# Attention's weighted sum of values as three passes of split operands, with its loop over key heads written out

## What was changed

The values of a key head are loaded in two parts. The first three key tiles are split into `val_hi` (ScalarE) and `val_lo` (GpSimd); the fourth stays float32. The turned probabilities are split in the same way: ScalarE copies each turned tile to `probT_hi`, VectorE subtracts that from PSUM to `probT_lo`, and of the last tile the diagonal block is kept as float32. The weighted sum takes three passes over 512, 384 and 256 columns and one float32 matmul over the last 128. The hardware loop over key heads becomes a Python loop. Other lines move the raw value weights to other buffers and adapt the counts of semaphores. The core of the diff:

```diff
-            with engine.Fori(0, NKV - 1) as j:
+            for j in range(NKV - 1):
                 body(j, False)
...
+                def split_val_lo(j, b):
+                    pool.wait_ge(val_hi_done, j * BATCH + b + 1)
+                    pool.tensor_tensor(val_lo[:, b, :, :], val_raw[:, :, :], f32(val_hi[:, b, :, :]), ALU.subtract)\
+                        .then_inc(val_lo_done, 1)
...
+                def split_val_hi(j, b):
+                    act.wait_ge(val_loaded[b], j * 32 + 32)
+                    act.activation(val_hi[:, b, :, :], val_raw[:, :, :], ACT.Copy).then_inc(val_hi_done, 1)
...
-                    def turn(i):
-
-                        s = s_index(i, QT - 1)
+                    def turn(i, q):
+
+                        s = s_index(i, q)
+                        bank = ps_t[s % 2]
                         act.wait_ge(t_done, j * NS + s + 1 + AHEAD)
-                        act.activation(probT[:, i % 2, 0:QT, (QT - 1) * P:QT * P],
-                                       ps_t[s % 2][:, :].rearrange("p (k n) -> p k n", k=QT), ACT.Copy)\
-                           .then_inc(pt_act, 1)
+                        if q == KF:
+                            act.activation(probT_end[:, i % 2, :], bank[:, KF * P:QT * P], ACT.Copy).then_inc(pt_hi, 1)
+                        act.activation(turned_to(probT_hi, i, q), turned_from(bank, q), ACT.Copy).then_inc(pt_hi, 1)
...
                     for i in range(SLOTS):
                         exp_of(i, 0)
+                        if i >= 1:
+                            turn(i - 1, 0)
                         exp_of(i, 1)
+                        if i >= 1:
+                            turn(i - 1, 1)
                         hi_of(i, 0)
...
                         exp_of(i, 2)
                         if i >= 1:
-                            turn(i - 1)
+                            turn(i - 1, 2)
...
                         exp_of(i, 3)
+                        if i >= 1:
+                            turn(i - 1, 3)
                         hi_of(i, 1)
                         if i >= 1:
                             out_hi(i - 1)
...
                     def turn(i, q):
                         s = s_index(i, q)
-                        dve.wait_ge(t_done, j * NS + s + 1 + AHEAD)
-                        dve.tensor_copy(probT[:, i % 2, 0:q + 1, q * P:(q + 1) * P],
-                                        ps_t[s % 2][:, 0:(q + 1) * P].rearrange("p (k n) -> p k n", k=q + 1))\
-                           .then_inc(pt_dve, 1)
+                        dve.wait_ge(pt_hi, j * (SLOTS * (QT + 1)) + i * (QT + 1) + q + 1 + q // KF + AHEAD)
+                        dve.tensor_tensor(turned_to(probT_lo, i, q), turned_from(ps_t[s % 2], q),
+                                          f32(turned_to(probT_hi, i, q)), ALU.subtract).then_inc(pt_lo, 1)
...
                         for q in range(QT):
                             score_bias(i, q)
-                            if i >= 1 and q < QT - 1:
+                            if i >= 1:
                                 turn(i - 1, q)
                             if q >= 1:
                                 over_sum(i, q - 1)
...
-                        for k in range(QT):
-                            mm = pe.matmul(ps_o[:, k * P:SEQ], val[:, b, k, :], probT[:, i % 2, k, k * P:SEQ],
-                                           start=k == 0, stop=k == QT - 1)
-                        mm.then_inc(o_done, 1)
+                        for k in range(KF):
+                            hi, lo = [x[:, i % 2, 4 * k:KF * k + QT, :].rearrange("p q n -> p (q n)") for x in (probT_hi, probT_lo)]
+                            mm3(pe, ps_o[:, k * P:SEQ], val_hi[:, b, k, :], val_lo[:, b, k, :], hi, lo, k == 0, False)
+                        pe.matmul(ps_o[:, KF * P:SEQ], val_end[:, b, :], probT_end[:, i % 2, :], start=False, stop=True)\
+                          .then_inc(o_done, 1)
```

More of the change, by code:

```diff
@@ L379, in attention_phase @@
         k_lo = p.sb("k_lo", [P, BATCH, SEQ], F32R)
-        val = p.sb("val", [P, BATCH, QT, HD])
+        KF = QT - 1
+        val_raw = p.sb("val_raw", [P, KF, HD])
+        val_hi = p.sb("val_hi", [P, BATCH, KF, HD], F32R)
+        val_lo = p.sb("val_lo", [P, BATCH, KF, HD], F32R)
+        val_end = p.sb("val_end", [P, BATCH, HD])
         dist_sb = p.sb("dist", [P, SEQ])
@@ L383, in attention_phase @@
         prob = p.sb("prob", [P, QT, SEQ])
-        probT = p.sb("probT", [P, 2, QT, SEQ])
+        probT_hi = p.sb("probT_hi", [P, 2, KF * KF + 1, P], F32R)
+        probT_lo = p.sb("probT_lo", [P, 2, KF * KF + 1, P], F32R)
+        probT_end = p.sb("probT_end", [P, 2, P])
         att_hi = p.sb("att_hi", [P, BATCH, GH, SEQ], F32R)
@@ L394, in attention_phase @@
         val_dram = nc.dram_tensor("val_scratch", [NKV, P, TT, HD], F32, kind="Internal").ap()
-        wv_raw = probT[:, :, :, :].rearrange("p a k n -> p (a k) n").rearrange("p (v c) n -> p v c n", v=VB)
+        wv_raw = [x[:, :] for x in norm.m.delta + norm.m.xn + norm.m.spare] \
+            + [x[:, :, :].rearrange("p k n -> p (k n)") for x in head.w_raw]
         wv_hi = att_hi[:, :, :, :].rearrange("p v c n -> p v c n")
@@ L406, in attention_phase @@
         val_loaded = [p.sem(f"val_loaded{b}") for b in range(BATCH)]
+        val_hi_done = p.sem("val_hi_done")
+        val_lo_done = p.sem("val_lo_done")
         x_loaded = [p.sem(f"x_loaded{k}") for k in range(2)]
@@ L427, in attention_phase @@
         t_done = p.sem("t_done")
-        pt_dve = p.sem("pt_dve")
-        pt_act = p.sem("pt_act")
+        pt_hi = p.sem("pt_hi")
+        pt_lo = p.sem("pt_lo")
         o_done = p.sem("o_done")
@@ L490, in s_index, with turned_to, turned_from @@
             return i * QT + q
+        def turned_to(dst, i, q):
+            return dst[:, i % 2, q:q + KF * min(q, KF - 1) + 1:KF, :]
+        def turned_from(bank, q):
+            n = min(q, KF - 1) + 1
+            return bank[:, 0:n * P].rearrange("p (k n) -> p k n", k=n)
         def norm_bank(t):
@@ L513, in _ @@
                             for c in range(HT):
-                                sp.dma_start(wv_raw[:, v, c, :], w_v[v, :, c, :]).then_inc(wv_loaded[v * HT + c], 16)
+                                sp.dma_start(wv_raw[v * HT + c], w_v[v, :, c, :]).then_inc(wv_loaded[v * HT + c], 16)
                 for e in range(NV):
@@ L522, in _ @@
                 for b in range(BATCH):
-                    sp.dma_start(val[:, b, :, :], val_dram[0, :, b * QT:(b + 1) * QT, :]).then_inc(val_loaded[b], 16)
+                    if b:
+                        sp.wait_ge(val_lo_done, b)
+                    at = b * QT
+                    sp.dma_start(val_raw[:, :, :], val_dram[0, :, at:at + KF, :]).then_inc(val_loaded[b], 16)
+                    sp.dma_start(val_end[:, b, :], val_dram[0, :, at + KF, :]).then_inc(val_loaded[b], 16)
                 def load_val(j, b):
                     sp.wait_ge(o_done, j * SLOTS + (b + 1) * GH)
-                    sp.dma_start(val[:, b, :, :], val_dram[ds(j + 1, 1), :, b * QT:(b + 1) * QT, :]
+                    sp.wait_ge(val_lo_done, j * BATCH + BATCH + b)
+                    at = b * QT
+                    sp.dma_start(val_raw[:, :, :], val_dram[ds(j + 1, 1), :, at:at + KF, :]
                                  .rearrange("a p q d -> p (a q) d")).then_inc(val_loaded[b], 16)
+                    sp.dma_start(val_end[:, b, :], val_dram[ds(j + 1, 1), :, at + KF, :]
+                                 .rearrange("a p d -> p (a d)")).then_inc(val_loaded[b], 16)
                 def body(j, last):
@@ L563, in _ @@
                 for b in range(BATCH):
-                    sp.wait_ge(val_loaded[b], 16 * NKV)
+                    sp.wait_ge(val_loaded[b], 32 * NKV)
                 sp.wait_ge(coef_loaded, 16 * NKV)
@@ L590, in _ @@
                     head_bias(h)
+                split_val_lo(0, 0)
                 def body(j, last):
@@ L596, in body @@
                             .then_inc(wo_lo_done, 1)
+                        if h == 2:
+                            split_val_lo(j, 1)
                     if last:
@@ L618, in body @@
                         head_bias(slot - GH)
+                    split_val_lo(j + 1, 0)
                 iterations(pool, body)
@@ L639, in _ @@
                             act.wait_ge(wv_loaded[e], 16)
-                            act.activation(wv_hi[:, v, c, :], wv_raw[:, v, c, :], ACT.Copy).then_inc(wv_hi_done, 1)
+                            act.activation(wv_hi[:, v, c, :], wv_raw[v * HT + c], ACT.Copy).then_inc(wv_hi_done, 1)
                             if e < len(FIRST):
@@ L643, in _ @@
                                 piece_to_hi(FIRST[e], e % 2)
-                act.sem_inc(pt_act, AHEAD)
+                act.sem_inc(pt_hi, AHEAD)
+                def split_val_hi(j, b):
+                    act.wait_ge(val_loaded[b], j * 32 + 32)
+                    act.activation(val_hi[:, b, :, :], val_raw[:, :, :], ACT.Copy).then_inc(val_hi_done, 1)
```

(33 more changed lines are left out.)

## The program it belongs to

```python
qkv = hidden_states @ w_qkv
scores = jnp.einsum('bqhgd,bkhd->bhgqk', q, k) * scale
attn = jax.nn.softmax(scores + bias[None], axis=-1)        # bias is -inf above the diagonal
out = jnp.einsum('bhgqk,bkhd->bqhgd', attn, v).reshape(B, S, NH * D)
return out @ w_o
```

## The kernel as it stood

| | |
|---|---|
| time, median of 3 runs (lowest to highest) | 2890.55 us (2887.79 to 2897.64) |
| the profiled execution's own time, its span | 2898.36 us, 2896.6 us |
| busy over the span: PE, DVE, ACT, POOL | 2759.7, 1887.8, 1514.3, 1107.6 us |
| attention's loop, 95 to 860 us of the span: PE, DVE, ACT, POOL busy | 726.25, 468.22, 323.36, 122.00 us |
| granted TensorE clock in that stretch (share of full speed) | 0.99 |

### Profiler output for the unedited kernel

The page is one execution under the profiler, slowest core; times in us unless marked ns, Lnnn a source line. Parts: engine busy times, 40 slices in busy tenths (PEclk is TensorE's granted clock), DMA queues, the critical chain, the costliest instruction groups (busy, mean ns, idle before and its releaser), DMA issues.

```text
span 2896.6 us, 43105 instructions
## 1 busy us (share of the span) xinstructions
PE 2759.7 (95%) x14440; PEld 2170.9 (75%) x14440; DVE 1887.8 (65%) x3691; ACT 1514.3 (52%) x2501; POOL 1107.6 (38%) x907
## 2 busy tenths in 40 slices
PE   6999999999998989999999999999999999999998
PEld 5777777777777777778777777777777777777766
DVE  4555655565574447767767767766776767667786
ACT  2433443344345427566566566566566566556552
POOL 2111111111120013545555554654554555554562
PEclk9999999999999988999999999999999999999998
DMA  3110111001102113223223222223213222222221
GB/s 121 56 33 25 29 33 33 25 29 33 40 19 69 55 57 108 76 63 84 75 57 84 74 61 84 71 57 84 74 54 88 70 61 84 70 60 83 69 78 37
DMA packets 111743, 178.11 MB, mean 61 GB/s; under 512 B 25281, under 2 KB 37297, under 8 KB 111473
## 3 DMA queue, kind: packets, MB, share of 16 engines
q1 hardware_dynamic: 111584, 176.05, 21.1%
HBM read 164.72 MB, written 11.27 MB: 61 GB/s over the span
## 4 chain that ended last, share of the span: by engine, by line
PE 53%; DVE 5%; issue 2%; ACT 1%; POOL 1%; DMA 0%; DVEq 0%; SPq 0%; ACTq 0%; POOLq 0%
PE scan_ps_a L87 9%; PE scan_ps_a L89 8%; PE scan_ps_a L88 8%; PE scan_ps_r L2589 4%; PE scan_ps_out L87 4%; PE scan_ps_out L89 4%; PE scan_ps_out L88 4%; PE scan_ps_r L2601 3%; PE scan_ps_r L2612 2%; PE scan_ps_r L2557 2%; PE scan_ps_l L2575 2%; PE scan_ps_l L2576 2%; DVE scan_dec L2223 1%; POOL scan_state L1776 1%; DVE scan_yg_lo L2280 1%
## 5 line engine op out<-in xcount | busy, mean ns | idle before, releaser
L1761 POOL TENSOR_TENSOR scan_w_lo<-scan_w_raw,scan_w_hi 128x512 fp32r<-128x512 f32 x192 | 273.1, 1423 | 339.0 <-ACT scan_w_hi L1893 339.0
L2180 DVE SCALAR_TENSOR_TENSOR scan_cv<-scan_ps_a,scan_conv,scan_cv 128x511 f32<-128x511 f32 (+2 forms) x480 | 358.2, 746 | 30.8 <-ACT scan_cv L1922 19.4
L87 PE MATMUL scan_ps_a<-all_xnT_hi,scan_w_hi 128*128 128x512 f32 x768 | 323.2, 421 | 1.2 <-DVE scan_cv L2180 1.1
L89 PE MATMUL scan_ps_a<-all_xnT_hi,scan_w_lo 128*128 128x512 f32 x768 | 301.3, 392 | 0.0
L88 PE MATMUL scan_ps_a<-all_xnT_lo,scan_w_hi 128*128 128x512 f32 x768 | 300.5, 391 | 0.0
L2223 DVE TENSOR_TENSOR scan_dec<-scan_dec,scan_cbm 128x512 f32<-128x512 f32 x256 | 253.8, 1000 | 63.0 <-ACT scan_dec L1970 61.7
L659 ACT ACTIVATE attn_prob<-attn_prob,attn_row_min 128x128 f32<-128x128 f32 (+3 forms) x256 | 144.2, 563 | 256.6 <-DVE attn_row_min L806 253.4
L87 PE MATMUL scan_ps_out<-scan_wo_hi,scan_yg_hi 128*128 128x512 f32 x512 | 208.1, 406 | 21.5 <-issue 19.2
L89 PE MATMUL scan_ps_out<-scan_wo_hi,scan_yg_lo 128*128 128x512 f32 x512 | 204.6, 400 | 0.0
L88 PE MATMUL scan_ps_out<-scan_wo_lo,scan_yg_hi 128*128 128x512 f32 x512 | 204.3, 399 | 0.0
L595 POOL TENSOR_TENSOR attn_wo_lo<-attn_wo_raw,attn_wo_hi 128x512 fp32r<-128x512 f32 x32 | 41.1, 1285 | 421.2 <-ACT attn_wo_hi L713 421.2
(11 more groups left out here) (345 smaller groups left out, 7414.4 us busy)
## 6 DMA issues: line engine op xcount, KB each, us to landing
scan_w_raw<-in_m_w_in SPq DMA_DIRECT2D x288, 256.0 KB, 2.6
scan_ecs<-ecs_scratch SPq DMA_DIRECT2D x96, 256.0 KB, 4.1
scan_wo_raw<-in_m_w_out SPq DMA_DIRECT2D x64, 256.0 KB, 2.8
attn_wq_raw<-in_w_qk SPq DMA_DIRECT2D x40, 256.0 KB, 2.8
attn_wo_raw<-in_w_o SPq DMA_DIRECT2D x32, 256.0 KB, 2.8
middle_w_raw<-in_w_gate_up SPq DMA_DIRECT2D x24, 256.0 KB, 2.8
val_scratch<-attn_prob SPq DMA_DIRECT2D x16, 256.0 KB, 2.3
attn_val<-val_scratch SPq DMA_DIRECT2D x16, 256.0 KB, 2.6
```

The lines of the kernel that those rows point to most:

```text
L87: pe.matmul(out, l_hi, r_hi, start=start, stop=False)
L89: return pe.matmul(out, l_lo, r_hi, start=False, stop=stop)
L1761: pool.tensor_tensor(w_lo[n % RING][:, :, :], w_raw[n % RAW][:, :, :], f32(w_hi[n % RING][:, :, :]), ALU.subtract).then_inc(w_lo_done, 1)
L2180: ins = dve.scalar_tensor_tensor(out=cv[n % 2][:, k:SEQ], in0=bank[:, 0:SEQ - k], scalar=conv_sb[:, n, CONV_K - 1 - k:CONV_K - k], in1=cv[ ...
```

## Measured

Slower: a run takes 7.3% more time than it did.

The changed kernel takes 3104.34 us (median of 6 runs, 3097.18 to 3106.39) against 2890.77 us; the ratio is 1.0729, 95% interval 1.0709 to 1.0748, so it is slower by about 214 us. Its profiled execution took 3106.39 us, with a span of 3104.6 us.

A forecast was written before the change was run, and what follows sets the result against it. TensorE set attention's pace before (busy 726 of 765 us), the VectorE and ScalarE series after. Three slots gaining 5.7 us and four 3.65 give 31.7 us per iteration, about 250 over eight, less overlap: 3125 us, range 3050 to 3185.

The forecast's parts named there:

- a series of steps on VectorE and ScalarE: Attention, per slot: score steps, exponentials, reads, copies, subtractions, normalisations, handovers in series, 10.2 us; 13.6 us with weighted sum, evictions, handovers.
- The weighted sum's term: Attention on TensorE: three split passes 1.55 us plus unsplit columns about 0.2, so 1.75 us for 2.07.
- the forecast gain of 20 us on TensorE: Attention: 0.3 us saved on each of 64 weighted sums; won only if TensorE stays the limit, 2870 us; faster 0.05.
- The slots with one piece: Attention slots with one projection: about 7.9 us before, 13.6 us after; three per iteration gain 5.7 us.
- overlap: Attention: an unsized deduction from the about 250 us added over eight iterations.

## Afterwards

### Why the prediction was right in direction and near in size

The prediction was 3125 us, slower, by a series of steps on VectorE and ScalarE; 3104.34 us was measured, 213.6 us more than before where 234 had been forecast. The mechanism was as forecast; that the size came out so near is in part luck, as terms of the sum were wrong in both directions. (A slot is the work on one query head of one sequence, with four query tiles; a piece is a projection that TensorE runs within a slot; the stage is attention from its first to its last weighted sum of values.)

**The main cause was as forecast.** The change makes VectorE's subtraction wait for a ScalarE copy that stands behind an exponential, which waits for VectorE's score step, and VectorE makes its next score step behind the subtraction. TensorE, busy 717 of the stage's 755.5 us before the change, waits 126.1 us ahead of its weighted sums, where it had waited 0.7 us. With the four copies put ahead of the exponentials, and every engine's work the same, the kernel took 2880.59 us, 0.9948 of the kernel before in the same runs: all of the loss was gone. With the copies first and the subtraction made to wait for the exponential all the same, it took 2994.49 us (a single run): that dependence alone is worth about 114 us, and needs no added work on any engine. With the copies in the series too, but TensorE kept busy in the waits by matmuls that nobody reads, it took 3056.23 us, 62 us more; and with the waits empty, as the change has them, 3104.34 us, another 48 us through the lower clock: the 64 weighted sums hold TensorE for 169.7 us in place of 123.0. (These two steps are approximate: the run that keeps TensorE busy does so ahead of 49 of the 64 weighted sums, so the clock's share may be more than 48 us.) The Trainium skill, in "TensorE: Matmul & The Clock Gate", Part 1, says that ScalarE's and VectorE's queues are strictly first in, first out; the trace agrees: in the changed kernel TensorE turned the last tile of a slot from 412.03 us on, and ScalarE's copy of it started at 416.22 us, behind the exponential that started at 415.34 us.

**The written-out loop was rightly left out of the sum.** Alone, in the kernel before, it gave a ratio of 1.0015 (1.000 to 1.003), at most some 9 us.

**The weighted sum's term was mis-sized in the changed kernel.** The prediction put 1.75 us for a weighted sum in three passes in place of 2.07 us in float32, and left the clock out. That holds at the full clock: with the copies first it was 1.71 us. But in the changed kernel the engine has stood idle for about 2.1 us ahead of most weighted sums, and the sum then often runs at the lower level, 1.2 instead of 2.4 GHz: of 57 sums behind a wait, 42 held TensorE for 2.45 us or more. The stretches just behind three waits, of 2.34, 2.20 and 2.14 us (first and last us, length, then busy us of PE, PEld, DVE, ACT and POOL; the granted clock is the third number from the end, ahead of DMA share and GB/s):

```profile
349.20:352.50 3.30, 3.30 (x12) 3.01 (x12) 1.46 (x4) 0.00 (x0) 0.00 (x0) 0.50 0.00 0
362.80:366.10 3.30, 3.30 (x11) 3.01 (x12) 1.59 (x5) 0.00 (x0) 0.00 (x0) 0.50 0.00 0
377.05:379.10 2.05, 2.05 (x13) 1.90 (x14) 1.58 (x5) 0.00 (x0) 0.00 (x0) 1.00 0.00 0
```

Two of the three run at 0.50, the third at 1.00: the fall does not follow every wait. At the lower clock sums of 2.91 and 3.26 us were seen, 1.2 to 1.5 us more than forecast, and inside the series. So the forecast gain of 20 us on TensorE was not to be had in the changed kernel; with matmuls of no use filling the waits, the clock of the stage was 0.98 instead of 0.92 and 48 us came back. With the copies first the gain was there, about 17 us: the stage took 738.9 us in place of 755.5. The Trainium skill's page "TensorE: Matmul & The Clock Gate", section "HAM oscillation — how this bites in real kernels", describes bursts of matmuls that start at the half clock after each wait for data. The trace agrees in part: the clock was 0.50 behind waits for VectorE of 2.34 and 2.20 us, which are shorter than the waits for DMA described there, and 1.00 behind one of 2.14 us.

**The series itself was forecast too long.** For the stretch from the first score step of a slot to the weighted sum, with a piece taken midway, the prediction had 10.9 us; the trace has 9.49 us (407.86 to 417.35). The durations had been added up whole, but a row's duration ends after the next instruction has started: the accumulator read that follows an exponential is listed with 0.19 us, and the copy behind it starts 0.09 us after it (415.97, 416.06). From the start of a weighted sum to the next score step it had 3.4 us, and the trace has 4.54 us (403.32 to 407.86), by the lower clock: the sum held TensorE for 2.91 us of it, not 1.75. The two errors nearly cancel, by luck: 14.3 us was forecast for a slot with two pieces, and 14.0 to 14.2 us measured.

**The slots with one piece were mis-sized before the change.** They were said to take 7.9 us (a slot of 10.64 us less a projection), and each of three in an iteration to grow by 5.7 us. Before, two weighted sums stand 8.79 us apart there, as TensorE already waits for VectorE's score step in such a slot (0.62 us once in the slot, at 297.80 us); after, 13.61 or 12.09 us, by whether the sum at the slot's start ran at the lower clock (3.30 us) or not (1.84 us). So two of them grow by 4.8 and 3.3 us; the third, with the slot that turns nothing ahead of it, by 3.5 us (29.51 to 32.96). An iteration grew from 97.10 to 122.83 us, by 25.7 us and not by 31.7, and these slots are most of the difference. The forecast's sum was 250 us, from which it took 16 us for overlap without saying where; eight times 25.7 is 206 us.

### What to carry to other kernels

When an operation moves to another engine, as the copies here moved from VectorE to ScalarE, write down the order of the instructions on both engines and follow one tile through it: a copy placed behind an instruction that waits for the consumer's own previous step closes a loop, and idle time on both engines (VectorE 61% busy and ScalarE 42% before) does not help, as both wait for each other within a slot. Put work whose input is ready ahead of work that has yet to wait, and look for it in the timeline as an engine that waits for a step whose operands were long there. Add up a series by start-to-start distances from the timeline, not by the durations of rows, and allow for a lower TensorE clock behind new waits.

### What the runs showed of the hardware

Adding 441 matmuls of no use to TensorE's stream, in the waits ahead of attention's weighted sums, made the changed kernel 48 us faster (3104.34 to 3056.23 us), because the granted clock of the stage rose from 0.92 to 0.98. With the copies put ahead of the exponentials and only the subtraction's wait for the exponential put back, TensorE also stood idle ahead of most weighted sums, and the clock of the stage was 0.99: behind 54 waits of 0.61 to 1.76 us no sum held TensorE for more than 1.93 us. In the changed kernel the clock was 0.50 just behind waits of 2.20 and 2.34 us and 1.00 behind one of 2.14 us. Nor does a longer wait always cost more: the sums behind seven waits of 1.94 to 2.00 us took 3.22 to 3.33 us, and eleven of twelve behind waits of 2.12 to 2.14 us took 1.82 to 1.92 us. So the lower clock is not a fixed price for a wait.
